# Loading expert blocks by scatter pass, with seven result buffers and a row ring of 14, in a two-layer kernel with routed experts

## The diff under test

- The scatter takes k in the other order, 7 to 0, so that the lowest expert of each token goes first. Each k is a *pass* of 16 DMAs. Even passes count on one semaphore, odd ones on another, and from pass 2 on GpSimd waits until pass n-2 has landed.
- `block_needs`, new on VectorE beside shared tile 3, writes for each of the first 32 blocks (`CAREFUL`) how many even and odd passes must have landed for its expert. `block_rows` reads these two numbers into registers and waits for them; from block 32 on it relies on one wait for all passes.
- The row ring has 14 places instead of 12; SP issues 6 rows ahead of the loop and row g+6 in iteration g, where it was 12 and g+9.
- The result ring has 7 places instead of 4, in both layers.
- The waits for fills and stores stand ahead of the last pass. Five adds are issued inside it, one after every third scatter. The copy of the second layer's token numbers stands in front of add 32.

```diff
-RING, LAG = 12, 3
+RING, AHEAD = 14, 6
-WD_RING, YB_RING = 3, 4
+WD_RING, YB_RING = 3, 7
+PASS = 16 * NT
+CAREFUL = 32
+EARLY_ADDS, ADD_EVERY = 5, 3
...
             def block_rows(g):
                 n, b = layer(g)
+                if g < CAREFUL:
+                    counts = [sp.value_load(need[0:1, n_, g:g + 1], min_val=PASS, max_val=PASS * TOPK0 // 2)
+                              for n_ in range(2)]
+                    for n_ in range(2):
+                        sp.wait_ge(passes[n_], counts[n_])
+                elif g == CAREFUL:
+                    for n_ in range(2):
+                        sp.wait_ge(passes[n_], PASS * TOPK0 // 2)
                 if g >= RING:
...
-            sp.wait_ge(scattered[0], 16 * SCATTERED[0])
-            for g in range(RING):
+            sp.wait_ge(needs_known, 1)
+            for g in range(AHEAD):
                 block_rows(g)
             experts_in(1)
...
-                if g >= LAG and g - LAG + RING < NB0:
-                    block_rows(g - LAG + RING)
+                if g + AHEAD < NB0:
+                    block_rows(g + AHEAD)
...
-            for k in range(TOPK0):
+            for n in range(TOPK0):
+                if n >= 2:
+                    pool.wait_ge(passes[n % 2], PASS * (n // 2))
+                if n == TOPK0 - 1:
+                    pool.wait_ge(filled, 16 * FILLED)
+                    pool.wait_ge(acc_st, 16 * BATCH)
                 for t in range(NT):
-                    scatter_rows(0, t, k)
-            pool.wait_ge(scattered[0], 16 * SCATTERED[0])
-            v.tensor_copy(tok_id, cst[:, C_NAT1:C_NAT1 + NT]).then_inc(ids_made, 1)
-            pool.wait_ge(filled, 16 * FILLED)
-            pool.wait_ge(acc_st, 16 * BATCH)
-            for g in range(NB0):
+                    scatter_rows(0, t, TOPK0 - 1 - n, passes[n % 2])
+                    if n == TOPK0 - 1 and t % ADD_EVERY == ADD_EVERY - 1 and t // ADD_EVERY < EARLY_ADDS:
+                        add_rows(t // ADD_EVERY)
+            for g in range(EARLY_ADDS, NB0):
+                if g == CAREFUL:
+                    for n in range(2):
+                        pool.wait_ge(passes[n], PASS * TOPK0 // 2)
+                    v.tensor_copy(tok_id, cst[:, C_NAT1:C_NAT1 + NT]).then_inc(ids_made, 1)
                 add_rows(g)
...
+            def block_needs():
+                dve.wait_ge(table_done, 1)
+                e = table[0:1, 0:CAREFUL]
+                for low in (2, 4, 6):
+                    for n in range(2):
+                        at = passes_[:, n]
+                        if low == 2:
+                            last = v.tensor_scalar(at, e, float(low + n), None, ALU.is_ge)
+                        else:
+                            last = v.scalar_tensor_tensor(out=at, in0=e, scalar=float(low + n), in1=at,
+                                                          op0=ALU.is_ge, op1=ALU.add)
+                    link(last)
+                v.tensor_scalar(need[:], passes_[:], float(PASS), float(PASS), ALU.mult, ALU.add).then_inc(needs_known, 1)
```

More of the change, by code:

```diff
@@ L100 @@
 FILLED = FILLS * (ACCS0 + ACCS1 - 1) + 1
-SCATTERED = (NT * TOPK0, NT * TOPK1)
+SCATTERED = NT * TOPK1
+PASS = 16 * NT
+CAREFUL = 32
+EARLY_ADDS, ADD_EVERY = 5, 3
 TABLE_AT = 2
@@ L143, in build @@
         RING_AT = W_AT + E0 * EXPERT_BYTES
-        SUMS_AT = RING_AT + 13888
+        SUMS_AT = RING_AT + 16192
         BUF_AT = SUMS_AT + 33024
         BESIDE_AT = BUF_AT + 6144
-        SMALL_AT = BESIDE_AT + 11264
+        SMALL_AT = BESIDE_AT + 14080
         main = region(ACC_AT, RING_AT)
@@ L178, in build @@
         table = small("table", [1, COLS0], I32)
+        need = small("need", [1, 2, CAREFUL], I32)
         table1 = small("table1", [1, COLS1], I32)
@@ L220, in build @@
         over = early("over", [P, E0, NT])
+        passes_ = early("passes_", [1, 2, CAREFUL])
         a_nat = early("a_nat", [P, 4, D])
@@ L289, in build @@
         ends_blank = sem("ends_blank")
-        scattered = [sem(f"scattered{n}") for n in range(2)]
+        passes = [sem(f"passes{n}") for n in range(2)]
+        scattered = sem("scattered")
+        needs_known = sem("needs_known")
         acc_st = sem("acc_st")
@@ L507, in _ @@
             sp.dma_start(dn1[:], wdn1).then_inc(gu1_in, 16)
-            sp.wait_ge(scattered[1], 16 * SCATTERED[1])
+            sp.wait_ge(scattered, 16 * SCATTERED)
             for g in range(NB0, ALL_BLOCKS):
@@ L546, in _, with scatter_rows @@
                     .then_inc(bo_added, 1)
-            def scatter_rows(n, t, k):
+            def scatter_rows(n, t, k, done):
                 pool.indirect_dma_start(xg[n], bass.IndirectOffsetOnAxis(
-                    ap=(slot_int1 if n else slot_int)[:, t, k:k + 1], axis=0), tokw[:, t, :], None)\
-                    .then_inc(scattered[n], 16)
+                    ap=(slot_int1 if n else slot_int)[:, t, k:k + 1], axis=0), tokw[:, t, :], None).then_inc(done, 16)
             def add_rows(g):
@@ L591, in _ @@
                 for t in range(NT):
-                    scatter_rows(1, t, k)
+                    scatter_rows(1, t, k, scattered)
             for g in range(NB0, ALL_BLOCKS):
@@ L1400, in beside_tile0 @@
                     expert_table(0)
+                if t == TABLE_AT + 1:
+                    block_needs()
             for c in range(NBLK):
```

## The computation

```python
x  = x + attn0(norm(x)) + ffn0(norm(x))     # layer 0: linear attention; 32 experts, 8 of them per token, and a shared one
x  = x + attn1(norm(x)) + ffn1(norm(x))     # layer 1: gated linear attention; 8 experts, 2 per token, and a shared one
# one expert: h = silu(x @ wg.T) * (x @ wu.T);  acc += cw[:, None] * (h @ wd.T)   (inner width 176)
```

## Baseline

| | us |
|---|---|
| median of three runs | 1018.84 (1015.52 to 1022.83) |
| profiled execution, own time | 1013.84 |
| its span, first to last instruction | 1012.0 |
| TensorE busy | 839.7 (83%) |
| GpSimd busy | 492.9 (49%) |
| VectorE, ScalarE busy | 359.2, 312.7 |
| mean granted TensorE clock, share of full | 0.924 |

### Profiler output for the unedited kernel

How to read it: one execution, slowest core, us unless ns; L and a number is a source line. 1 busy time by engine, 2 the same in 40 slices (tenths; PEclk the granted TensorE clock), 3 DMA queues, 4 the chain that set the end, 5 groups by cost and what they waited for, 6 DMA issues and landing times.

```text
span 1012.0 us, 15484 instructions
## 1 busy us (share of the span) xinstructions
PE 839.7 (83%) x3786; PEld 592.4 (59%) x3786; DVE 359.2 (35%) x1047; ACT 312.7 (31%) x845; POOL 492.9 (49%) x383
## 2 busy tenths in 40 slices
PE   2969997830699998999999999950889999999960
PEld 2737754630465665666666666630856667777750
DVE  4642246720132332333333333333351353344442
ACT  4221121200233333333333333311421223354530
POOL 4017576776265665666666666541207314333320
PEclk9989998985799999999999999985599999999995
DMA  9349972442799899899988998989403415443357
GB/s 354 156 176 368 393 249 104 139 162 106 218 298 289 193 200 251 184 184 185 186 183 186 184 189 184 199 194 223 131 6 118 135 15 98 67 68 61 48 83 176
DMA packets 110402, 175.71 MB, mean 174 GB/s; under 512 B 13584, under 2 KB 82832, under 8 KB 107960
## 3 DMA queue, kind: packets, MB, share of 16 engines
q1 hardware_dynamic: 68944, 116.16, 36.6%
q0 software_dynamic: 36768, 54.39, 29.0%
q10 hardware_dynamic: 4608, 4.20, 1.7%
HBM read 94.50 MB, written 80.19 MB: 173 GB/s over the span
## 4 chain that ended last, share of the span: by engine, by line
PE 37%; POOL 27%; issue 16%; DMA 13%; DVE 4%; ACT 2%; SPq 1%; POOLq 0%; DVEq 0%; ACTq 0%
POOL accs L558 15%; POOL xg L549 12%; PE banks L847 10%; DMA accs<-yb,xb 9%; PE banks L873 7%; PE banks L832 2%; PE banks L690 2%; PE banks L858 2%; PE banks L672 2%; PE banks L714 2%; PE banks L663 1%; PE banks L615 1%; PE banks L920 1%; PE banks L624 1%; PE banks L989 1%
## 5 line engine op out<-in xcount | busy, mean ns | idle before, releaser
L558 POOL DMA_INDIRECT accs<-yb,xb x198 | 312.2, 1577 | 309.2 <-ACT yb L1128 254.9
L847 PE MATMUL banks<-wgu,xt 128*128 x636 | 234.2, 464 | 0.3 <-ACT xt L1116 0.3
L1528 DVE SCALAR_TENSOR_TENSOR hid<-sg,xb,banks 128x176 f32<-128x176 f32 x198 | 78.7, 397 | 382.7 <-ACT sg L1122 382.7
L549 POOL DMA_INDIRECT xg<-tok,slot_int x160 | 157.2, 982 | 107.5 <-issue 64.1
L873 PE MATMUL banks<-wd,ht 88*128 88x256 f32 x636 | 184.9, 384 | 11.3 <-issue 8.3
L1116 ACT COPY xt<-banks 128x256 f32<-128x256 f32 x198 | 73.8, 373 | 275.4 <-PE banks L832 275.4
L832 PE MATMUL banks<-cst,xb 128*128 128x128 f32 x396 | 108.2, 275 | 46.8 <-DMA xb<-xg 45.7
L873 PEld LDWEIGHTS banks<-wd,ht 88*128 88x128 f32 x636 | 97.1, 192 | 55.3 <-issue 39.2
L847 PEld LDWEIGHTS banks<-wgu,xt 128*128 128x128 f32 x636 | 97.3, 192 | 41.2 <-issue 26.6
L832 PEld LDWEIGHTS banks<-cst,xb 128*128 128x128 f32 x396 | 56.0, 142 | 89.2 <-DMA xb<-xg 47.1
L858 PE MATMUL banks<-cst,hid 128*88 128x128 f32 x396 | 108.1, 274 | 0.0
(11 more groups left out here) (208 smaller groups left out, 865.6 us busy)
## 6 DMA issues: line engine op xcount, KB each, us to landing
xb<-xg SPq DMA_DIRECT2D x198, 144.5 KB, 3.5
wd<-in_wdn SPq DMA_DIRECT2D x159, 176.0 KB
accs<-zeros SPq DMA_DIRECT2D x20, 544.0 KB, 12.1
xg<-blank_rows SPq DMA_DIRECT2D x7, 1156.0 KB, 18.3
wgu<-in_wgu SPq DMA_DIRECT2D x20, 352.0 KB, 6.1
accs<-yb,xb POOLq DMA_INDIRECT x198, 5.2
wgu<-in_wgu SPq DMA_DIRECT2D x1, 2816.0 KB, 26.7
gu<-in_wgu SPq DMA_DIRECT2D x1, 2816.0 KB
```

The source lines that it names most:

```text
L549: pool.indirect_dma_start(xg[n], bass.IndirectOffsetOnAxis(ap=(slot_int1 if n else slot_int)[:, t, k:k + 1], axis=0), tokw[:, t, :], None)\
L558: pool.indirect_dma_start(accs[a], bass.IndirectOffsetOnAxis(ap=xb[:, g % RING, ROW_ID:ROW].bitcast(U32), axis=0), yb[:, g % YB_RING, :], ...
L847: mm = pe.matmul(bank[2 + g % 2][:, 0:2 * F0], xt[:, g % 2, k, :], w[:, bass.ds(expert[g], 1), k, :].rearrange("p a n -> p (a n)"), start= ...
L1528: v.scalar_tensor_tensor(out=hb_[:, g % 2, :], in0=sg[:, g % 2, :], scalar=weight, in1=bank[2 + g % 2][:, F0:2 * F0], op0=ALU.mult, op1=AL ...
```

## Forecast, written ahead of the run

The prediction took TensorE as the bound of the first layer's blocks, with a hole before them while rows waited for the scatter. 15 - 2.5 - 1 = 11.5, rounded to 12, took the median 1018.84 to 1006.8 us; range 997 less 2 to 1016.

## On the chip

New time over old: 0.9855, so faster.

| | before | after |
|---|---|---|
| median of four runs, us | 1017.46 (1015.52 to 1022.83) | 1001.24 (999.34 to 1006.12) |
| profiled execution, own time | 1013.84 | 1001.71 |
| its span | 1012.0 | 999.8 |

The ratio of the times is 0.9855, 95% interval 0.9822 to 0.9889: faster by 1.1 to 1.8%. Ratios leave out runs in a slower state of the chip, of which there was one (e8, 987.03 us). Forecast were 1006.8 and, for the profiled execution, 1002. The size is nearly right; what follows shows that its terms are not, and that a part of the change which the prediction priced at nothing is worth as much as the whole.

What follows compares the result with a forecast made beforehand.

Steps and rivals of the forecast that it cites:

- The hole and its cause: Before the first layer's blocks TensorE idles from 214.8 to 260, as the first row load waited 42.6 us for the scatter.
- SP's reads become the bound: In the first 32 blocks, register reads raise SP's work from 2.2 to 3.8 us an iteration, slower than TensorE's 2.5.
- The pair's price: Two register reads on SP ahead of each of the first 32 row loads: 1.6 us with two waits, bounds 1.3 to 1.9.
- the gain at block 28: Result 28 copied at about 328.8 instead of 343.9: 15 us gained, not the 41 us of the first row.
- Rival A: SP's register reads don't bind, because pairs overlap or other waits hide them: gain 21 us, 997 us; chance 0.2.
- Shared DMA engines: From 228 to 266, scatters, rows and expert loads together want more than the DMA moves: cost 2.5 us (0 to 6).
- rival B: Scatters, first rows and expert loads together make landings 10 us to block 12 or so: gain 3, 1016 us; chance 0.22.
- The lead of six: Rows issued six blocks ahead stall TensorE at landings over 5.0 us, where second-layer weights load: 1 us (0 to 3).
- The end of the first layer: Adds end in two chains there, so a later TensorE costs nothing below 6 us and a faster one gains nothing.
- Rival C: Slower: steady-stretch row landings over 5.0 us stall the lead of six; at 6.1 us 27 net lost, 1046; chance 0.08.
- Seven result buffers keep the adds off the path: In the last scatter pass, result 11 needs add 4 (268.5) with seven buffers, but add 7 with the old four.
- The sum: Whole kernel: 15 - 2.5 - 1 = 11.5, rounded to 12 us gained; gains of 1 to 25 by its bounds.

Runs made afterwards that it cites:

- e8: e7 with eight early adds, one after every second scatter, instead of five after every third: 981.28 us, ratio 0.9624 to the kernel before.
- e2: The changed kernel with its 64 register reads on SP replaced by constants for these inputs, semaphore waits the same: 987.92 us, ratio 0.9712 to the kernel before.
- e3: The changed kernel with one pair of register reads for four blocks, 8 pairs instead of 32: 990.01 us, ratio 0.9749 to the kernel before.
- e4: The changed kernel with the old four result buffers instead of seven: 1002.86 us, ratio 0.9884 to the kernel before.
- e5: The changed kernel with rows loaded nine blocks ahead instead of six, ring still 14: 993.05 us, ratio 0.9776 to the kernel before.
- e7: The changed kernel with one pair of register reads for four blocks and rows nine ahead: 980.77 us, ratio 0.9655 to the kernel before.
- e1: The kernel before, scatter passes counted on two semaphores in turn, GpSimd waiting for pass n-2, rows still waiting for all scatters: 1000.25 us, ratio 0.9849.
- e10: The kernel before, first-layer scatters counted on eight semaphores, one for each pass, without GpSimd waits between passes: 1000.98 us, ratio 0.989.
- e6: The changed kernel with eight semaphores, one for each pass, and without GpSimd's waits for its own earlier passes: 1001.05 us, ratio 0.9849 to the kernel before.
- e9: The kernel before, first-layer scatters counted on two semaphores by even and odd tile, without GpSimd waits in between: 1010.18 us, ratio 0.9973.

## Review

### Why the prediction was right, and where it was not

**The hole and its cause**: right. No semaphore wait of a row cost more than 0.4 us (the first eleven blocks all belong to expert 0, by e2's list; the prediction had row 6 with expert 1 or 2). The match of the start is in part luck: SP's first register read began at 212.9, 2.2 us before the forecast 215.1, because the attention of this execution lay earlier. By the forecast's sum the first row load was due at 216.7 and the first transpose near 219; they came at 214.92 and 218.41.

**SP's reads become the bound**: right in mechanism, and e2 and e3 show it: without them result 28 comes 14 us earlier. The pair's price was right as well: from the start of a down-weight issue to that of the row behind it pass 1.95 us in the mean of rows 7 to 31, without reads 0.40, so a pair cost 1.55 us against 1.6. It varied, and so did its loads. The two waits, for which the forecast had no row, cost 0.07 where they stand alone (row 32). One read's load took 0.48 us in the median of 64 in the changed kernel, but 0.26 at least:

```profile
L443 SPq TENSOR_LOAD <-need x64: 261/480/908, 212.9 to 317.5; - x64
```

Still row 31 left at 318.09 instead of 323.3, and the gain at block 28 was 20.7, not 15. Row 6 was on time (230.09 against 230.45), since SP, though 2.2 us early, then waited 2.6 us longer than forecast for block 0's down product. Rows 7 to 31 took 88.0 us instead of 92.85. The pairs make 1.35 of these 4.85 us; the rest is SP's other work, which was sized too large: 1.27 us from an expert load to the next down weights, not 1.38, and 1.21 from a row to the next down weights in loops 21 to 25, not 1.37. In e4, whose attention ended as in before, row 31 left at 319.86 and the gain at block 28 is 18.3. Rival A (the reads don't bind) is excluded by e2.

By the 600 ns that the Trainium skill ("DMA: Bandwidth & Descriptors", "Latency and other measured facts") gives as the floor of such a load, a pair would be about 1.9 us (an estimate from the page's figure), further above the measured 1.55; the loads' 0.48 us in the median and 0.26 at least lie under that floor, and the measurement decides. The same line says that the compiler unrolls such loads fourfold to amortise them; e3 is not that unrolling, but one pair for four blocks spreads the cost likewise, and it took 990.01 us where the changed kernel took 1001.24.

**Shared DMA engines, 2.5 us**: not there in the changed kernel. Rows landed (from issue to the data being in) in 4.2 us in the median of 228 to 266, where the forecast feared 7, and in 3.4 in the steady stretch; rival B needed 10. The landings of 228 to 266, 376 to 386 and 426 to 446 (line 452, against the earlier trace rows):

```profile
DMA to landing us min/median/max: 2.9/4.2/5.6
...
DMA to landing us min/median/max: 6.3/7.3/8.1
...
DMA to landing us min/median/max: 3.2/3.4/3.7
```

SP's own pace throttled the loads. Where e2 took the reads away, the median in 228 to 266 was 6.4 us and the lead over the kernel before shrank from 40.9 us at block 0 to 36.7 at block 12 and 34.8 at 28: the term belongs to the kernel without the reads, and is larger there.

**The lead of six, 1 us (0 to 3)**: wrong in size. The changed kernel lost 5.6 us between blocks 28 and 50 and 2.6 between 145 and 158, and e5 got 7.8 of the 10.0 us back that were lost between 28 and 158. How much of it falls on 28 to 50 differs between executions: e4, with the same lead, lost 0.5 there and e5 2.1. The mechanism is the predicted one: where second-layer weights are loaded, landings passed 5.0 us, 7.3 in the median of three rows in 376 to 386 and not the 6.1 of four before; in the forecast's own formula, (7.3 - 5.0) x 2, that is 4.6 us. The end of the first layer, where the DMA engines moved 239 GB/s in 640 to 660 against 184 in 400 to 600, I had put at nothing; TensorE waited 7.0 us for rows there, where before, e5 and e7 waited for none. Rival C, landings of over 5.0 us everywhere, is excluded by the 3.4 us above.

**Seven result buffers keep the adds off the path**: fell with e4. The step that failed is the end of the last pass, put at 266 with add 4 near 262.5. It ended at 254.6, add 4 was issued at 251.71, with the stops gone; so the limit of the adds lies well before the one of SP's pace that it was to "nearly touch". Adds landed in 6.1 us in the median of 228 to 266, which puts add 4 at about 257.8, and result 11, which needs its buffer, was copied at 266.71 (the forecast states 267.5; its own terms give 266.4). With four buffers result 11 needs add 7, issued at 258.69 and in at about 264.8 by the same estimate: still in time. Whether the ring would have mattered with the stops was not tried.

**The stops**: not in the prediction at all. The new semaphores were priced as waits, at nothing; as counters they give 14 us (e1, e10). In the changed kernel this gain should hardly show, because SP's reads, not the scatter, set the pace up to block 31; that is read from SP's rows, as no run has the early start together with the stops. So the change has two gains that overlap: the shorter scatter, worth 11 to 15 us alone (e10 and e1, by their ratios), and the early start, worth some 20 us on top of it only when reads and lead are repaired (e7 against e1: 0.9655 and 0.9849). As it was made, the early start gives nothing beyond e1.

**The sum**: 20.7 - 5.6 - 1.8 - 2.6 + 1.6 = 12.3 us at the last block, against a forecast of 12 made of 15 - 2.5 - 1 and a rounding. That it came so near is luck: a gain too small and costs too small partly cancelled, and some 2 us of the 12.3 belong to the earlier scatter of this execution. (The low end of the forecast's gains, 15 - 9.6 - 6, is -0.6 and not the 1 it states.) The median moved 16.2 us, some 4 more than the profiled executions; the ratio's interval, 11 to 18 us, holds both.

### What to carry to other kernels

When GpSimd's indirect DMAs pause at regular distances with no releaser in the profile, look at what they count on before looking at their size: here a semaphore for each group of scatters, a few lines, was worth as much as a reordered schedule. A register read in line on a queue is a price per iteration; once it makes that queue slower than the engine it feeds, an early start is handed back block by block, and reading once for several blocks restores it. Shortening a prefetch lead is paid where other loads lengthen the landing, not in the steady stretch, so price it there.

### What the runs showed of the hardware

- GpSimd's indirect DMAs paused every 28 issues, four times in 128, for 7.2 us where scatters took 7.5 us to land (85 to 120, by the changed kernel's rows) and for 2.4 to 2.7 us later, where they landed in 2.7 us in the median (160 to 195, e10's rows). With counts by pass no pause was left (e1, e6, e10); with two counts in turn each pause was one scatter shorter (e9). What GpSimd needs at that point the traces do not show; my idea is that it must know an old scatter as finished, for which a count that newer scatters add to is no proof until all of them are in. That is argued, not shown. The Trainium skill ("DMA: Bandwidth & Descriptors", "Why a DMA increments its semaphore by 16 and not by 1") states what the second half rests on: where two DMAs in flight share one semaphore, a wait for the first one's count can pass before that one has fully landed, because early completions of the second fill the count. No run here shows that by itself; the pauses of e9 and their absence in e10 are what the idea would give. Of a pause at issue the section says nothing.
- A register read on SP took 0.26 to 0.91 us for its load alone, in one loop of one kernel (the row above); in before, on line 424, 17 of them in 286 to 330 took 0.45 to 0.47 us and all 159 took 0.44 to 0.79.
- Eight pairs of reads among 32 blocks could not be told from none (0.9749 and 0.9712, intervals that overlap); 32 pairs cost 14 us.
